# Four reordered engine programs, and one clearing of semaphores at the end of a graph-network kernel

## What was changed

The four lists are put in another order; no step of the block is added or dropped. `data.load_adj` moves on GpSimd from the third place to behind the second tile's `high` and `low`, and `data.load_adjtb` from layer 0 to the border of layers 2 and 3. On TensorE the `awake` steps stand elsewhere; on VectorE `end.terms` goes into layer 3, and `end.combine` ahead of the last normalization. The clearing of the semaphores and the barrier behind the block are taken out, and all semaphores are cleared in the last line; the general branch saves, clears and restores them. The core of the diff (the starts of three lists, the end of VectorE's, and the program's end):

```diff
 @block.gpsimd
-            l0.set_parts(pool, 0); const.set_idle(pool); data.load_adj(pool); l0.set_parts(pool, 1); l0.values(pool, nc.gpsimd, 0)
-            l0.set_parts(pool, 2); l0.high(pool, nc.gpsimd, 1); l0.low(pool, nc.gpsimd, 1); l0.values(pool, nc.gpsimd, 1)
+            const.set_idle(pool); l0.set_parts(pool, 0); l0.set_parts(pool, 1); l0.values(pool, nc.gpsimd, 0)
+            l0.high(pool, nc.gpsimd, 1); l0.low(pool, nc.gpsimd, 1); data.load_adj(pool); l0.values(pool, nc.gpsimd, 1)
...
+            data.load_adjtb(pool); l3.biased(pool, 0); r2.root_pool(pool, 1); l3.biased(pool, 1); r2.root_pool(pool, 2)
...
 @block.vector
-            l0.clear(dve); const.set_tiles(dve); const.ident_b(dve); l3.set_tiles(dve); const.copies0(dve); l0.top_lanes(dve, 0)
+            const.set_tiles(dve); const.ident_b(dve); l0.clear(dve); const.copies0(dve); l0.top_lanes(dve, 0); l0.top_all(dve, 0)
...
-            l3.finish(dve, 3, 1, 2); r3.statistics(dve, 3, 0, 1); r3.statistics(dve, 3, 1, 2); r3.normalize(dve, 3, 0, 1)
-            r3.normalize(dve, 3, 1, 2); end.terms(dve); end.combine(dve); end.decide(dve)
+            r3.statistics(dve, 0, 0, 2); end.terms(dve); l3.mask(dve, nc.vector, 2, 2); r3.normalize(dve, 0, 0, 2)
...
+            l3.finish(dve, 3, 0, 1); l3.finish(dve, 3, 1, 2); r3.statistics(dve, 3, 0, 1); r3.statistics(dve, 3, 1, 2)
+            end.combine(dve); r3.normalize(dve, 3, 0, 1); r3.normalize(dve, 3, 1, 2); end.decide(dve)
 @block.tensor
-            const.awake(pe, 0); const.product0(pe); const.awake(pe, 1); l0.hidden(pe, 0, 0); l0.hidden(pe, 0, 1)
-            l0.hidden(pe, 1, 0); l0.top_row(pe, 0); l0.top_column(pe, 0); const.awake(pe, 2); l0.hidden(pe, 1, 1)
+            const.awake(pe, 0); const.product0(pe); const.awake(pe, 2); l0.hidden(pe, 0, 0); l0.hidden(pe, 0, 1)
+            l0.hidden(pe, 1, 0); l0.top_row(pe, 0); const.awake(pe, 3); l0.top_column(pe, 0); const.awake(pe, 1); const.awake(pe, 4)
...
 # build()
-            nc.clear_and_free_semaphores(sems)
+            return sems
+
+        def closed(f, *args):
+
+            nc.clear_and_free_semaphores(phase(f, *args))
             nc.all_engine_barrier()
...
-        phase(layers, pb, k, c, data, rec1, adjbad, rsum, rall, flag, stored, out_ngd)
+        sems = phase(layers, pb, k, c, data, rec1, adjbad, rsum, rall, flag, stored, out_ngd)
 
         some = nc.values_load(flag[0:1, 0:1], min_val=0, max_val=1)
         with nc.If(some > 0):
             nc.sync.wait_ge(stored, 16 * (T + 1))
+            held = nc.snapshot_sems()
+            nc.clear_and_free_semaphores(sems)
             nc.all_engine_barrier()
...
+            nc.restore_sems(held)
         nc.gpsimd.wait_ge(stored, 16 * (T + 1))
-        nc.clear_and_free_semaphores([stored])
+        nc.clear_and_free_semaphores(sems + [stored])
```

More of the change, by code:

```diff
@@ L1203, in _ @@
[L1203 to L1207, removed]
@@ new lines, in _ @@
+            l0.set_parts(pool, 2); l0.set_parts(pool, 3); l0.high(pool, nc.gpsimd, 2); l0.low(pool, nc.gpsimd, 2)
+            l0.divide(pool, nc.gpsimd, 0); l0.residual(pool, nc.gpsimd, 0); l0.high(pool, nc.gpsimd, 3)
+            l0.values(pool, nc.gpsimd, 2); l0.low(pool, nc.gpsimd, 3); l0.divide(pool, nc.gpsimd, 1); l0.values(pool, nc.gpsimd, 3)
+            l0.residual(pool, nc.gpsimd, 1); l0.divide(pool, nc.gpsimd, 2); l0.residual(pool, nc.gpsimd, 2)
+            l0.residual(pool, nc.gpsimd, 3); l1.residual(pool, 0); r1.root_pool(pool, 0); l1.residual(pool, 1); l1.residual(pool, 2)
@@ new lines, in _ @@
+            r1.root_pool(pool, 1); r1.root_pool(pool, 2); l1.residual(pool, 3); r2.root_pool(pool, 0); r1.root_pool(pool, 3)
+            data.load_adjtb(pool); l3.biased(pool, 0); r2.root_pool(pool, 1); l3.biased(pool, 1); r2.root_pool(pool, 2)
+            l3.mask(pool, nc.gpsimd, 0, 0); l3.mask(pool, nc.gpsimd, 0, 1); l3.biased(pool, 2); l3.mask(pool, nc.gpsimd, 1, 0)
+            l3.mask(pool, nc.gpsimd, 1, 1); r2.root_pool(pool, 3); l3.biased(pool, 3); l3.mask(pool, nc.gpsimd, 2, 0)
+            l3.mask(pool, nc.gpsimd, 2, 1); l3.mask(pool, nc.gpsimd, 3, 0); l3.mask(pool, nc.gpsimd, 3, 1)
@@ L1216, in _ @@
             l0.copy_hidden(act, 2, 0); l0.copy_hidden(act, 2, 1); l0.copy_rows(act, 0, 0); l0.copy_shift(act, 1); l0.factors(act, 1)
-            l0.copy_rows(act, 0, 1); l0.copy_hidden(act, 3, 0); l2.check(act, 0); l0.bases(act, 1); l0.copy_shift(act, 2)
-            l0.copy_hidden(act, 3, 1); l0.factors(act, 2); l0.copy_rows(act, 1, 0); l0.copy_sums(act, 0, 0); l0.copy_rows(act, 1, 1)
-            l0.copy_turned(act, 0, 0); l0.copy_shift(act, 3); l0.copy_sums(act, 0, 1); l0.copy_rows(act, 2, 0); l0.bases(act, 2)
@@ L1220, in _ @@
[L1220 to L1242, removed]
+            l0.copy_hidden(act, 3, 0); l0.copy_rows(act, 0, 1); l0.copy_hidden(act, 3, 1); l0.bases(act, 1); l0.copy_shift(act, 2)
@@ new lines, in _ @@
+            l0.factors(act, 2); l0.copy_sums(act, 0, 0); l0.copy_rows(act, 1, 0); l0.copy_rows(act, 1, 1); l0.copy_shift(act, 3)
+            l0.copy_turned(act, 0, 0); l0.copy_sums(act, 0, 1); l0.copy_rows(act, 2, 0); l0.copy_turned(act, 0, 1)
+            l0.copy_sums(act, 1, 0); l2.check(act, 0); const.bounds(act); l0.factors(act, 3); l0.copy_turned(act, 1, 0)
+            l0.copy_sums(act, 1, 1); l2.check(act, 1); l0.bases(act, 2); l0.copy_rows(act, 2, 1); l2.check(act, 2)
+            l0.copy_turned(act, 1, 1); r0.root_act(act, 0); l0.bases(act, 3); l0.copy_rows(act, 3, 0); l2.check(act, 3)
@@ new lines, in _ @@
+            l0.copy_sums(act, 2, 0); l0.copy_rows(act, 3, 1); const.lengths(act); l0.copy_turned(act, 2, 0)
+            r0.normalize_act(act, 0); l0.copy_sums(act, 2, 1); const.sizes(act); l1.copy_xt(act, 0); r0.root_act(act, 1)
+            l0.copy_sums(act, 3, 0); l0.copy_turned(act, 2, 1); r0.normalize_act(act, 1); l1.column_exp(act, 0); l1.row_exp(act, 0)
+            l1.values_rest(act, 0); l1.copy_xt(act, 1); l0.copy_sums(act, 3, 1); r0.root_act(act, 2); l1.column_exp(act, 1)
+            r0.normalize_act(act, 2); l1.values_rest(act, 1); const.raised(act); l1.divide_rest(act, 0); l1.elu_exp(act, 0)
@@ new lines, in _ @@
+            l1.row_exp(act, 1); l1.copy_xt(act, 2); r0.root_act(act, 3); nc.scalar.preload_act_table_set("exp_and_others")
+            r0.normalize_act(act, 3); l1.column_exp(act, 2); l1.row_exp(act, 2); l1.copy_xt(act, 3); l1.divide_rest(act, 1)
+            l1.values_rest(act, 2); l1.elu_exp(act, 1); r1.normalize_act(act, 0); l1.divide_rest(act, 2); l1.column_exp(act, 3)
+            l1.elu_exp(act, 2); l2.copy_xt(act, 0); l1.values_rest(act, 3); l1.row_exp(act, 3); l2.tanh(act, 0)
+            r1.normalize_act(act, 1); l2.copy_xt(act, 1); l1.divide_rest(act, 3); l1.elu_exp(act, 3); r1.normalize_act(act, 2)
@@ new lines, in _ @@
+            l2.tanh(act, 1); l2.copy_xt(act, 2); r2.normalize_act(act, 0); l2.tanh(act, 2); l3.copy_xt(act, 0)
+            r1.normalize_act(act, 3); l2.copy_xt(act, 3); l3.copy_k(act, 0); l3.copy_q(act, 0); r2.normalize_act(act, 1)
+            l2.tanh(act, 3); nc.scalar.preload_act_table_set("natural_log_exp_and_others"); l3.exps(act, 0, 0); l3.copy_xt(act, 1)
+            l3.exps(act, 0, 1); l3.exps(act, 0, 2); l3.exps(act, 0, 3); l3.copy_k(act, 1); l3.copy_q(act, 1)
+            r2.normalize_act(act, 2); l3.copy_v(act, 0); l3.exps(act, 1, 0); l3.exps(act, 1, 1); l3.copy_xt(act, 2)
@@ new lines, in _ @@
+            l3.reciprocals(act, 0); l3.exps(act, 1, 2); l3.exps(act, 1, 3); l3.copy_v(act, 1); l3.copy_k(act, 2)
+            r2.normalize_act(act, 3); l3.copy_q(act, 2); l3.reciprocals(act, 1); l3.copy_xt(act, 3); l3.exps(act, 2, 0)
+            l3.exps(act, 2, 1); l3.exps(act, 2, 2); l3.copy_q(act, 3); l3.copy_k(act, 3); l3.exps(act, 2, 3); r3.root_act(act, 0)
+            l3.copy_v(act, 2); l3.exps(act, 3, 0); l3.exps(act, 3, 1); l3.exps(act, 3, 2); r3.normalize_act(act, 0)
+            l3.exps(act, 3, 3); l3.reciprocals(act, 2); r3.root_act(act, 1); l3.copy_v(act, 3); l3.reciprocals(act, 3, 0, 1)
@@ L1257, in _ @@
[L1257 to L1261, removed]
@@ L1262, in _ @@
-            l1.elu(dve, nc.vector, 2); l1.values(dve, 3); l2.values(dve, 0); l1.denominators(dve, 3); r1.normalize(dve, 1)
-            r1.statistics(dve, 2); l2.finish(dve, 0); l1.divide(dve, 3); r1.normalize(dve, 2); l1.elu(dve, nc.vector, 3)
-            r2.statistics(dve, 0); l2.values(dve, 1); r1.statistics(dve, 3); r2.normalize(dve, 0); l2.values(dve, 2)
-            r1.normalize(dve, 3); l2.finish(dve, 1); r2.statistics(dve, 1); l2.finish(dve, 2); r2.normalize(dve, 1)
-            r2.statistics(dve, 2); l2.values(dve, 3); r2.normalize(dve, 2); l3.mask(dve, nc.vector, 0, 2)
@@ L1267, in _ @@
-            l3.mask(dve, nc.vector, 0, 3); l2.finish(dve, 3); r2.statistics(dve, 3); l3.divide(dve, 0, 0, 2); r2.normalize(dve, 3)
-            l3.mask(dve, nc.vector, 1, 2); l3.mask(dve, nc.vector, 1, 3); l3.finish(dve, 0, 0, 2); r3.statistics(dve, 0, 0, 2)
```

(87 more changed lines are left out.)

27 lines of the change are left out of this document (removed).

## What the kernel has to compute

```python
x = _layernorm(x + _L0_gnn_ref(x, adj, W, a))           # 8 heads of additive attention, masked softmax
x = _layernorm(x + _L1_gnn_ref(x, adj, W, a))           # 1 head of the same kind, then elu
x = _layernorm(x + _L2_gnn_ref(x, nodemask, adj, ...))  # gated relations; only those with adj == r count
x = _layernorm(x + _L3_gnn_ref(x, adj, Wq, Wk, Wv, Wo, bo))  # 4 heads of dot-product attention
# additive attention, for one graph:
e = leaky_relu(e1[:, :, :, None] + e2[:, :, None, :], 0.2)
attn = softmax(where(adj == 0, -inf, e)); h_prime = attn @ Wh
```

## Where the time went without the edit

| what | before |
|---|---|
| time, median of 3 runs (lowest to highest) | 131.16 us (131.0 to 132.02) |
| the profiled execution's own time | 131.03 us |
| its span, slowest core (all: 124.0 to 127.1) | 127.1 us |
| mean granted TensorE clock, cores | 0.941 to 0.958 |
| busy: TensorE, VectorE, ScalarE, GpSimd | 80%, 71%, 68%, 42% |
| chain of waits: TensorE, VectorE, issue, ScalarE, GpSimd, DMA | 35%, 22%, 15%, 9%, 8%, 7% |

### Its profile

How to read it: one execution, slowest core, us unless ns; L and a number is a source line. 1 busy time by engine, 2 the same in 40 slices (tenths; PEclk the granted TensorE clock), 3 DMA queues, 4 the chain that set the end, 5 groups by cost and what they waited for, 6 DMA issues and landing times.

```text
span 127.1 us, 2968 instructions; the slowest of 8 cores (124.0 to 127.1 us)
## 1 busy us (share of the span) xinstructions
PE 102.2 (80%) x1002; PEld 72.2 (57%) x1002; DVE 90.8 (71%) x325; ACT 86.5 (68%) x203; POOL 53.9 (42%) x79
## 2 busy tenths in 40 slices
PE   4934998999999997957967678999999999865300
PEld 1623775677566676636646557587677688534300
DVE  3100519998999999599798797772938728887980
ACT  4021358847789858999984855799898889956710
POOL 7000057916756433333247374237573049930000
PEclk9997569999999999999999999999999999999955
DMA  4998892000009000000000000000000000200330
GB/s 103 215 283 292 287 370 85 5 0 8 0 3 157 13 0 5 3 0 0 0 3 0 0 0 5 0 0 3 0 5 0 5 0 3 88 0 0 124 123 0
DMA packets 3568, 6.94 MB, mean 55 GB/s; under 512 B 353, under 2 KB 1249, under 8 KB 3426
## 3 DMA queue, kind: packets, MB, share of 16 engines
q1 hardware_dynamic: 2882, 5.19, 13.0%
q0 software_dynamic: 672, 1.57, 5.7%
HBM read 6.24 MB, written 1.05 MB: 57 GB/s over the span
## 4 chain that ended last, share of the span: by engine, by line
PE 35%; DVE 22%; issue 15%; ACT 9%; POOL 8%; DMA 7%; SPq 1%; DVEq 0%; ACTq 0%; POOLq 0%
DMA xt<-in_xt 7%; PE banks L581 4%; DVE stats L88 4%; DVE pp L557 3%; PE banks L417 3%; PE banks L546 3%; POOL pp L993 3%; DVE pp L993 2%; PE banks L683 2%; POOL xb L1060 2%; PE banks L528 2%; PE banks L746 2%; PE banks L857 2%; PE banks L207 2%; DVE moments L92 2%
## 5 line engine op out<-in xcount | busy, mean ns | idle before, releaser
L557 DVE SCALAR_TENSOR_TENSOR pp<-banks,floor,adjt 128x1024 f32<-128x1024 f32 x16 | 19.8, 1260 | 0.4 <-PE banks L546 0.4
L993 POOL TENSOR_TENSOR pp<-pp,adjtb 128x512 f32<-128x512 f32 x8 | 10.6, 1325 | 9.4 <-ACT pp L985 9.4
L128 ACT ACTIVATE rows<-rows,offset,rstd 128x128 f32<-128x128 f32 x24 | 10.5, 488 | 4.3 <-DVE offset L115 4.1
L993 DVE TENSOR_TENSOR pp<-pp,adjtb 128x512 f32<-128x512 f32 x8 | 9.4, 1204 | 4.1 <-ACT pp L985 4.1
L565 POOL TENSOR_TENSOR yv<-wh,yv 128x512 f32<-128x512 f32 x4 | 4.4, 1094 | 16.8 <-ACT yv L474 16.8
L88 DVE BATCH_NORM_STATS2 stats<-rows 128x6 f32<-128x128 f32 x48 | 10.4, 279 | 1.5 <-POOL rows L636 1.5
L423 ACT COPY wh<-banks 128x288 f32<-128x288 f32 x8 | 3.2, 399 | 12.1 <-PE banks L417 12.0
L417 PE MATMUL banks<-first,xt 128*128 128x144 f32 x32 | 8.0, 417 | 3.4 <-DMA xt<-in_xt 3.4
L985 ACT ACTIVATE pp<-banks,nobound 128x512 f32<-128x512 f32 x16 | 10.1, 688 | 0.2 <-PE banks L974 0.2
L832 PE MATMUL banks<-w2b,xt 128*128 128x256 f32 x32 | 7.8, 387 | 2.9 <-ACT xt L818 1.8
L417 PEld LDWEIGHTS banks<-first,xt 128*128 128x128 f32 x32 | 7.0, 294 | 5.0 <-DMA xt<-in_xt 3.8
(11 more groups left out here) (197 smaller groups left out, 265.7 us busy)
## 6 DMA issues: line engine op xcount, KB each, us to landing
...
```

The lines of the kernel that those rows point to most:

```text
L128: ins = self.nc.scalar.activation(self.rows[:, a, :], self.rows[:, a, :], ACT.Identity, bias=self.offset[:, a:a + 1], scale=self.rstd[:, a ...
L557: self.nc.vector.scalar_tensor_tensor(self.pp[:, g], self.S[g % 2][:, :].rearrange("p (h n) -> p h n", n=N), self.floor[:, n:n + 1], self. ...
L993: ops.tensor_tensor(self.pp[n % 2][:, h], self.pp[n % 2][:, h], self.data.adjtb[:, tile(n), :].rearrange("p g n -> p (g n)"), ALU.mult).th ...
```

## A guess before measuring

Two stretches were to decide: TensorE's wait for xt at the start and the flag's serial chain at the end. Gains of 2 + 1.5 + 0.6 = 4.1 us gave 127.0 us, range 124.5 to 129.8.

## Measured

The edit saved 6.2% of the run time.

The kernel after takes 123.12 us (median of 4 runs, 122.95 to 123.26), the kernel before in the same rounds 131.08 us: a ratio of 0.938 with a 95% interval of 0.931 to 0.945, so about 8.0 us less. The forecast was 127.0 us.

What follows compares the result with a forecast made beforehand.

Steps and rivals of the forecast that it cites:

- The mechanism: Start: adj's 1 MB load on GpSimd's queue takes 74.5% of DMA time at 6 to 9 us, holding back xt.
- the term at the start: TensorE's 3.43 us wait for xt's second tile goes with adj loaded later: 2.5 us gained, 2 us kept.
- the three warming matmuls: Start, TensorE: they now stand ahead of the first product, 1.46 us for three, counted against the gain.
- The part that is kept: Stages behind the start, nearly filled on VectorE and TensorE: 2 us of the 2.5 us gained remain.
- The terms of the end: After the last normalization: 1.5 us from the flag's chain and 0.6 us from the clearing and one barrier.
- the flag: End, VectorE: 2.5 us chain partly moved earlier; about 2.0 us go, 1.5 us counted after costs.
- the clearing: Program's end: clearing and one barrier taken from between block and flag, an estimated 0.6 us.
- The way to the other side: Layer 3: GpSimd and ScalarE wait on each other, late bf16 adjacency delays masks; 133 us; slower by over 1% 0.06.

## Looking back

### Why the prediction was right in direction and wrong in size

**The main cause of the measured 8.0 us is the 1 MB load of adj, moved from 1.6 us to 15 us.** By itself, in the kernel before, it brought 126.31 us in place of 131.39 us; put back by itself into the kernel after, it cost 5.9 us (128.99 against 123.12 us; the kernel before took 131.39 and 131.08 us in those two rounds).

The mechanism was forecast rightly: two queues shared the DMA engines, and the one whose data is not wanted until later kept out the one that TensorE waited for. From 6 to 9 us the software queue had moved 0.69 MB and the other 0.18 MB. Both had about as many packets (89 and 93), but 7.8 KB and 1.9 KB in each. By the Trainium skill (DMA: Bandwidth & Descriptors, section "Queues, rings and completion order") each DMA engine takes turns between the queues that have work, a packet at a time. By that rule the queue with the larger packets gets the larger share of the bytes, and the two counts of this core agree, if what the profile counts as a packet is what an engine moves in one turn. On the other cores the two counts lie further apart (from 92 against 68 to 86 against 101), and the software queue moved the most bytes on each of them.

**The step that failed is the size of the term at the start: 2.5 us gained, of which 2 us were to be kept.** VectorE's first large weight operation (the first weights, below) started on the slowest cores at 19.28 us before and 13.10 us after, 6.2 us earlier; the medians of the cores give 5.1 us. The load moved by itself brought 5.1 us of time. Two things were missed in that term, and a third came out about as forecast.

- The price of the clock. The forecast counted a wait of 3.43 us as 3.43 us. But behind the wait TensorE ran at 0.50 to 0.54 of its clock for 6.4 us, and from the row maximum's product to the first weights the slowest core needed 7.18 us, now 4.97 us: 2.2 us on top. On the other cores it was 0.9 to 1.6 us, and 1.4 us in the median. The run that kept the late xt but filled part of the wait with products on zeros shows that price alone: a core whose clock stayed at 1.00 needed 4.99 us for it. The profile before had this in its row of the granted clock (0.7, 0.5 and 0.6 of full speed between 9.5 and 19 us), and the forecast did not read it. The Trainium skill (TensorE: Matmul & The Clock Gate, section "Part 1: The HAM clock gate (the "warmup" mystery)") says that the array gets half of its clock after idling and the full clock again when busy; the 0.50 behind the wait agrees.
- The cost of the three warming matmuls that now stand ahead of the first product. The forecast took about half a microsecond off for them. They take 1.44 us at 4.11 us, where two took 1.01 us at 4.53 us, and the first product starts at 5.34 us in place of 5.33 us: no cost. With the wait gone and its four products at full clock, the row maximum's product came 4.0 us earlier (12.10 to 8.13 us; 3.7 us in the median).
- The part that is kept. The stages behind were to swallow half a microsecond. Between the first weights and the last normalization lay 102.5 us before and 103.2 us with the load late alone (medians), so 0.7 us of its 5.1 us was swallowed, near the forecast. In the whole change it lay 102.8 us.

The slowest core sets the time. The cores' first weights started between 16.2 and 19.3 us before and between 12.2 and 13.1 us after, so the slowest core gained more than the median. The wait alone did not make it the slowest: another core waited 4.42 us and not 3.43 us, began the row maximum's product at the same time (12.13 us), and started its first weights 1.25 us sooner, as its clock had fallen during the wait and was back at 1.00 from 15.5 us.

**The terms of the end were right within the span and too small in time.** The end is the flag (which says whether the general program has to follow) and the clearing of the semaphores with its barrier. Forecast were 1.5 us for the flag and 0.6 us for the clearing, 2.1 us; no row stood behind the 0.6 us. From the last normalization to the span's end it went from 5.25 to 3.2 us (medians), 2.05 us less. In time, the load late alone took 126.31 us, and with the flag and the clearing moved too 123.72 us: 2.6 us, although its first weights started half a microsecond later in its rounds (medians 13.28 and 12.75 us). With the flag's steps put back to the end the kernel took 125.02 us, 1.9 us more. The last normalization is indeed delayed by the steps put ahead of it, by about 0.3 us: from the last moments (mean and variance of the last rows) to its end it took 1.20 us before and 1.46 us after. The clearing is less clear: with the flag last, the new end of the program (all semaphores cleared in the last line) saves 0.6 us between the flag's decision and the span's end, as estimated. In the kernel after the flag is not what ends last, and with the old end put back as much time passed between the decision and the span's end as without it. It made the time 1.4 us longer (124.55 us); about half of this is a later start in those rounds, and about 0.7 us lies outside the recorded span, which the forecast had not counted and whose cause stays open.

**The way to the other side did not come about.** The late bf16 adjacency was issued at 71.5 us and landed 7.5 us later, ahead of the first mask operation that reads it (81.6 us). A kernel with the old order and only the three moves (load, flag, clearing) took 123.72 us, so the new orders of layer 3 neither stalled nor gained anything beyond half a microsecond. The gain of three causes was wrongly weighed: about five of the eight microseconds were the load's, and two had been given to it.
